# Edge gates for eight tiles at once, and a relation stage with three pairs of PSUM banks

### What does this kernel compute?

```python
# layer 1 (filter): the gate of every edge
gate = silu(edge_attr @ W1.T + b1) @ W2.T + b2          # 40 -> 48 -> 48
gate = gate + adapt_logit
msg  = gate * h[dst] * (cw * mj)[:, None]
agg  = segment_sum(msg, src)

# layer 2 (relations): one of eight weight pairs per edge
h1  = relu(einsum('ni,rij->nrj', inputs, weight1) + bias1)
h2  = einsum('nrj,rjo->nro', h1, weight2)
msg = h2[src, rel_type] * norm
agg = segment_sum(msg, dst)
x   = layernorm(x + relu(agg + bias2))
```

### What was edited?

- A gate now takes eight tiles: the attributes of two groups of four tiles stand one above the other on 80 partitions, the two weights stand as blocks on the diagonal of matrices of 80 x 96 and 97 x 96, and the results are copied back in tile order. There are 49 gates of this kind: 8 ahead of the counts, 6 ahead of the first ranking, one after every third unit of both rankings, 3 between them, and one last. Every load of attributes is of 80 partitions instead of 40.
- The one-hot of the partition is made against a line in float16 instead of float32.
- In the degrees and types loop the element products (`types(k - 1)`) are issued ahead of `degrees(k)`.
- The relation stage's products go to three pairs of banks in turn; x and h share one bank for their transposed parts, and the merge has one bank. VectorE's maxima are taken in single pairs with other work between them, the x parts are made a step earlier, the accumulator's additions go in two halves, and the merge's matrix products are issued behind the first product.

```diff
-        first, second = 10, 20
-        third = first + second + U
+        first, second, every = 8, 6, 3
+        third = first + second + U // every
+        fourth = third + 3
...
-                    v.tensor_scalar(poh[k % 2][:, i, :], c["lane"][:, :], st_["p"][:, t0 + i:t0 + i + 1], None,
+                    v.tensor_scalar(poh[k % 2][:, i, :], c["lane16"][:, :], st_["p"][:, t0 + i:t0 + i + 1], None,
...
-                if k < K:
-                    _, n = fours[k]
+                if k < U:
                     pe.wait_ge(attr_loaded[k % 2], 16 * (k // 2 + 1))
                     wait(pe, silued, k)
-                    t.matmul(ps[0:D, 6, 0:n * P], c["f1"][:, :], attr[k % 2][:, 0:n * P], start=True,
+                    t.matmul(ps[0:2 * D, 6, 0:FOUR * P], c["f1"][:, :], attr[k % 2][:, :], start=True,
                              stop=True).then_inc(hidden_mult, 1)
                 if k:
-                    _, n = fours[k - 1]
                     pe.wait_ge(silued, k)
                     wait(pe, gate_copied, k - 1)
-                    for i in range(n):
-                        last = t.matmul(ps[:, 7, i * D:(i + 1) * D], hidden[(k - 1) % 2][:, i * P:(i + 1) * P],
+                    for i in range(FOUR):
+                        last = t.matmul(ps[:, 7, i * 2 * D:(i + 1) * 2 * D], hidden[(k - 1) % 2][:, i * P:(i + 1) * P],
                                         c["f2"][:, :], start=True, stop=True)
                     last.then_inc(gate_mult, 1)
...
-                    if at is not None:
-                        gates(at + k)
+                    if k % every == every - 1 and at + k // every <= U:
+                        gates(at + k // every)
...
-            for k in range(third, K + 1):
+            for k in range(third, fourth):
                 gates(k)
-            search(1, None)
+            search(1, fourth)
+            for k in range(fourth + U // every, U + 1):
+                gates(k)
...
             for k in range(K):
-                degrees(k)
                 if k:
                     types(k - 1)
+                degrees(k)
...
+    def part_adds(self, dve, u, part):
+
+        j0, n = self.tiles[u]
+        W, half = self.W, STEP // 2
+        which = range(part * half, min((part + 1) * half, n))
+        _, at = self.nc.values_load_multi_w_load_instructions(
+            self.o.at[W][0:1, u, which[0]:which[-1] + 1], engines=[self.nc.vector.engine], min_val=0,
+            max_val=(NW - 1) * W, skip_runtime_bounds_check_because="windows are below NW by their making")
+        dve.wait_ge(self.main_summed, u + 1)
+        for i, window in zip(which, at):
+            done = (self.main_added, u + 1) if i == n - 1 else (self.added, (STEP - 1) * u + i + 1)
+            self.add(dve, self.acc[:, bass.ds(window, W)],
+                     PSUM_OF[self.nc][:, self.banks[u % 2], i * W:(i + 1) * W], *done)
...
-        wait(pe, self.main_added, u - 1)
+        wait(pe, self.main_added, u - 1 if self.banks[0] != self.banks[1] else u)
...
-        m = Merge(s, nc, c, order, W, acc, msgs, (6, 7), apart=False)
+        m = Merge(s, nc, c, order, W, acc, msgs, (7, 7), apart=False)
         units = ragged(NT, FOUR)
-        K, DEEP = len(units), 4
+        K, DEEP, PAIR = len(units), 5, 3
...
-            for i in range(-2, K + 1):
-                if i + 2 < K:
-                    high_x(i + 2)
+            for i in range(-3, K + 1):
+                if 0 <= i + 3 < K:
+                    high_x(i + 3)
+                if 0 <= i + 1 < K:
+                    take(xT, x_turned, first_at, xT_ready, i + 1)
                 if 0 <= i < K:
                     high_h(i)
-                if i + 2 < K:
-                    mid_x(i + 2)
-                if 0 <= i + 1 < K:
-                    take(xT, 4, x_turned, first_at, xT_ready, i + 1)
+                if 0 <= i + 3 < K:
+                    mid_x(i + 3)
                 if 0 <= i - 1 < K:
-                    take(hT, 5, h_turned, second_at, hT_ready, i - 1)
+                    take(hT, h_turned, second_at, hT_ready, i - 1)
...
+            for k in range(4):
+                mark(k)
+            for i in range(-3, K + 2):
                 if 0 <= i < K:
-                    choose_first(i)
-                if i + 2 < K:
-                    rest_x(i + 2)
-                if 0 <= i + 1 < K:
-                    low_x(i + 1)
+                    choose_first(i, 0)
                 if 0 <= i - 1 < K:
                     low_h(i - 1)
+                if 0 <= i < K:
+                    choose_first(i, 1)
+                if i >= 4 and (i - 4) // 2 < NU:
+                    m.part_adds(dve, (i - 4) // 2, i % 2)
                 if i >= 2:
-                    choose_second(i - 2)
+                    choose_second(i - 2, 0)
+                if 0 <= i + 3 < K:
+                    rest_x(i + 3)
+                if 0 <= i + 2 < K:
+                    low_x(i + 2)
+                if i >= 2:
+                    choose_second(i - 2, 1)
                 if 0 <= i < K:
                     rest_h(i)
                 if i >= 2:
                     message(i - 2)
-                if 0 <= i and 3 <= i + 3 < K:
-                    mark(i + 3)
-                if i >= 3 and i % 2 == 1:
+                if i >= 0 and i + 4 < K:
+                    mark(i + 4)
+                if i >= 3 and i % 2 == 1 and (i - 3) // 2 < NU:
                     m.main_hots(nc.vector, (i - 3) // 2)
-                if i >= 5 and i % 2 == 1:
-                    m.main_adds(dve, (i - 5) // 2)
-            done = (K + 1 - 5) // 2 + 1
-            for u in range(done, NU):
-                if u + 1 < NU and u + 1 > (K + 1 - 3) // 2:
-                    m.main_hots(nc.vector, u + 1)
-                m.main_adds(dve, u)
+            for u in range((K + 1 - 4) // 2 + 1, NU):
+                m.part_adds(dve, u, 0)
+                m.part_adds(dve, u, 1)
...
-                wait(pe, ready, k)
-                view = ps[0:KS, bank, :].bitcast(BF16)
+                wait(pe, ready, before)
+                view = ps[0:KS, 6, :].bitcast(BF16)
...
-                    wait(pe, chosen, x - 1)
+                    wait(pe, chosen, x - PAIR + 1)
                     for i in range(i0, i0 + n):
                         for r, (w, part) in enumerate(zip(weights, (0, 0, 1))):
-                            last = t.matmul(ps[:, 2 * (x % 2) + i - i0, 0:NK],
+                            last = t.matmul(ps[:, 2 * (x % PAIR) + i - i0, 0:NK],
...
-            for i in range(-2, K + 2):
+            for i in range(-1, K + 2):
                 if 0 <= i < K:
                     product(i, first_at, xT, xT_ready, ("r1a", "r1b", "r1c"))
-                if 0 <= i + 1 < K:
-                    pe.wait_ge(marked, 2 * DEEP + i + 2)
-                    turn(i + 1, 4, x_parted, xT_ready, x_turned)
-                if i >= 2:
-                    product(i - 2, second_at, hT, hT_ready, ("r2a", "r2b", "r2c"))
-                if 0 <= i - 1 < K:
-                    turn(i - 1, 5, h_parted, hT_ready, h_turned)
                 if i >= 4 and i % 2 == 0:
                     u = (i - 4) // 2
                     pe.wait_ge(written, min(2 * u + 2, K))
                     m.main_sums(pe, u)
+                if 0 <= i + 1 < K:
+                    pe.wait_ge(marked, 2 * DEEP + i + 2)
+                    turn(i + 1, x_parted, hT_ready, i - 1, x_turned)
+                if i >= 2:
+                    product(i - 2, second_at, hT, hT_ready, ("r2a", "r2b", "r2c"))
+                if 0 <= i - 1 < K:
+                    turn(i - 1, h_parted, xT_ready, min(i + 2, K), h_turned)
...
+        whole = np.zeros((P, NU * STEP, NA), a.dtype)
+        whole[:, :NT] = a
+        return whole.reshape(P, NU, 2, FOUR, NA).transpose(2, 4, 1, 3, 0).reshape(2 * NA, NU * FOUR * P)
```

More of the change, by code:

```diff
@@ L182, in load_constants @@
     c = {}
-    spec = dict(ident=[P, P], before=[P, P], ones=[P, P], spare=[P, 1], w0=[2 * (D + 1), 2 * D], f1=[NA, D],
-                f1b=[D, 1], f2=[D + 1, D],
+    spec = dict(ident=[P, P], before=[P, P], ones=[P, P], spare=[P, 1], w0=[2 * (D + 1), 2 * D], f1=[2 * NA, 2 * D],
+                f1b=[2 * D, 1], f2=[2 * D + 1, 2 * D],
                 gamma1=[P, D], beta1=[P, D], rb2=[P, D],
                 w3=[2 * (D + 1), 2 * D], gamma3=[P, D], beta3=[P, D], zline=[P, NZ],
-                rline=[P, NR], mean=[P, D], scale3=[P, D], upper=[P, P], lane=[P, P],
+                rline=[P, NR], mean=[P, D], scale3=[P, D], upper=[P, HI], lane=[P, P],
                 hline=[P, HI], lline=[P, LO], jcol=[P, 4])
@@ L192, in load_constants @@
     c["identb"] = keep.sb("identb", [P, P], BF16)
+    c["lane16"] = keep.sb("lane16", [P, P], F16)
     for name in ("r1a", "r1b", "r1c", "r2a", "r2b", "r2c"):
@@ L208, in load_constants @@
         block = ctx.enter_context(nc.Block())
-        loads = [("f1", d["f1"]), ("f1b", d["f1b"].unsqueeze(1)),
-                 ("embT", d["embT"]), ("adT", d["adT"]),
```

(90 more changed lines are left out.)

13 lines of the change are left out of this document (5 added, 8 removed).

### What did one profiled run look like?

How to read it: one execution, slowest core, us unless ns; L and a number is a source line. 1 busy time by engine, 2 the same in 40 slices (tenths; PEclk the granted TensorE clock), 3 DMA queues, 4 the chain that set the end, 5 groups by cost and what they waited for, 6 DMA issues and landing times. The chain is left out here.

```text
span 5656.9 us, 61270 instructions
## 1 busy us (share of the span) xinstructions
PE 3195.0 (56%) x18269; PEld 2526.8 (45%) x18269; DVE 3447.8 (61%) x8948; ACT 1093.4 (19%) x2473; POOL 2702.8 (48%) x2440
## 2 busy tenths in 40 slices
PE   4688585554266655355554426666666664666710
PEld 2355362222056654355554424444444654666710
DVE  4333676666444437767779966666666784444389
ACT  2123231111000002100015543333333010000211
POOL 0047877666477752477740027772000007776224
PEclk9999997656555555565555558888888555555555
DMA  1011011111411142122212211110000231111203
GB/s 29 26 29 29 24 18 25 35 35 33 153 18 19 19 20 88 62 40 39 39 31 48 50 40 20 20 20 6 1 1 1 90 113 21 19 19 18 69 25 111
DMA packets 296017, 212.83 MB, mean 38 GB/s; under 512 B 213670, under 2 KB 264824, under 8 KB 295712
## 3 DMA queue, kind: packets, MB, share of 16 engines
q1 hardware_dynamic: 151872, 90.45, 6.7%
q0 software_dynamic: 75072, 50.40, 5.7%
q10 hardware_dynamic: 68768, 68.25, 3.6%
HBM read 129.37 MB, written 79.43 MB: 37 GB/s over the span
## 5 line engine op out<-in xcount | busy, mean ns | idle before, releaser
L1061 POOL DMA_INDIRECT last_rows<-tmp_table,keep_take x391 | 426.0, 1089 | 934.2 <-SPq L1153 815.3
L1061 POOL DMA_INDIRECT l_rows<-tmp_table,keep_take x391 | 388.8, 994 | 564.9 <-POOLq L172 446.1
L519 POOL DMA_INDIRECT tmp_sorted<-sort_pay,sort_row x391 | 439.5, 1124 | 419.5 <-DVE sort_row L620 300.6
L1061 POOL DMA_INDIRECT gcn_rows<-tmp_table,keep_take x391 | 429.0, 1097 | 174.8 <-issue 118.9
L1061 POOL DMA_INDIRECT l_rows<-tmp_table,l_take x391 | 430.5, 1101 | 149.4 <-issue 118.8
L531 POOL DMA_INDIRECT tmp_sorted<-sort_cnt,sort_row x391 | 383.3, 980 | 189.9 <-issue 113.7
L598 DVE SCALAR_TENSOR_TENSOR sort_run<-psum,keep_before 128x128 f32<-128x128 f32 x782 | 172.5, 286 | 350.5 <-PE psum L761 350.5
L1419 PE MATMUL psum<-keep_identb,rel_parts 128*105 128x128 bf16 x1564 | 144.0, 245 | 399.2 <-issue 331.4
L1082 DVE TENSOR_TENSOR l_acc<-l_acc,psum 128x49 f32 (+2 forms) x1222 | 268.1, 219 | 164.8 <-PE psum L1125 8.9
L1344 DVE TENSOR_REDUCE rel_best<-psum 128x96 f32<-128x768 f32 x196 | 184.9, 956 | 238.6 <-PE psum L1429 238.6
L676 DVE SCALAR_TENSOR_TENSOR sort_run<-psum,sort_early 128x392 f32<-128x392 f32 x391 | 197.9, 562 | 217.0 <-PE psum L811 217.0
(11 more groups left out here) (328 smaller groups left out, 8936.9 us busy)
## 6 DMA issues: line engine op xcount, KB each, us to landing
flt_gate<-tmp_sorted SPq DMA_DIRECT2D x48, 208.0 KB, 2.4
tmp_table<-n_row ACTq DMA_DIRECT2D x14, 700.0 KB, 3.3
n_x<-tmp_table SPq DMA_DIRECT2D x28, 350.0 KB, 3.3
tmp_table<-sort_hot ACTq DMA_DIRECT2D x14, 686.0 KB, 4.2
sort_hot<-in_x ACTq DMA_DIRECT2D x14, 672.0 KB, 6.6
n_x<-in_x SPq DMA_DIRECT2D x14, 672.0 KB, 4.7
tmp_table<-l_acc ACTq DMA_DIRECT2D x28, 336.0 KB, 5.1
n_x<-tmp_table SPq DMA_DIRECT2D x28, 336.0 KB, 3.0
```

The costliest lines, as they stand in the source:

```text
L519: nc.gpsimd.indirect_dma_start(out=d["sorted"], in_=pay[:, t, :], in_offset=None, out_offset=bass.IndirectOffsetOnAxis(ap=row[0][:, t:t + ...
L1061: self.nc.gpsimd.indirect_dma_start(out=self.msgs[:, j * self.S:(j + 1) * self.S], out_offset=None, in_=table, in_offset=bass.IndirectOffs ...
```

### What were the times without the change?

| what | before |
|---|---|
| time, median of 3 | 5656.55 us |
| the profiled execution: its time, its span | 5658.85 us, 5656.9 us |
| busy: TensorE, VectorE, ScalarE, GpSimd | 3195.0, 3447.8, 1093.4, 2702.8 us |
| first ranking | 250 to 589 us |
| second ranking | 695 to 867 us |
| degrees and types | 870 to 1455 us |
| GpSimd's first scatter, last scatter | 343 us, 1473 us |
| scatters where nothing holds them | one every 1.27 us |
| relation stage | 3359 to 4378 us |

### What happened to the run time?

The edit saved 7.1% of the run time.

| what | before | after |
|---|---|---|
| time, medians of four runs | 5656.1 us | 5253.8 us (5250.58 to 5255.93) |
| ratio, 95% interval | | 0.9287 (0.927 to 0.9303) |
| the profiled execution: its time, its span | 5658.85, 5656.9 us | 5253.95, 5252.2 us |
| first ranking, second ranking (TensorE's products) | 253.5 to 580.1, 740.2 to 865.1 us | 170.3 to 339.6, 428.5 to 597.8 us |
| degrees and types | 870 to 1455 us | 602 to 1203 us |

The span lost 404.7 us: 225.3 up to the first gather, 176.4 between the first and the last transpose of the relation stage, and nearly nothing anywhere else.

What follows compares the result with a forecast made beforehand. The prediction held that in sorting and relation stage the engines wait for one another more than they work. 5656.6 - 190 (sorting) - 300 (relation stage) = 5167, stated as 5170 us, range 5070 to 5310.

Steps and rivals of the forecast that it cites:

- The last scatter: Sorting, type look-ups: GpSimd's scatters pace the stage at 1.27 us each, the last ending near 1282 us instead of 1473.
- A ranking with gates inside: Sorting: half as many gates of perhaps 4.6 us each, over both rankings, give about 5.0 us per unit, 245 us per ranking.
- 105 us "as before": Sorting: some 105 us between the two rankings, so the type look-ups start near 775 us instead of 870.
- The order of look-ups and degrees: Look-up loop: look-ups ahead of degrees and a cheaper one-hot bring 5.9 us per four tiles below GpSimd's 4 x 1.27 us.
- I take 7.2 us per step: Relation stage: 98 steps fall from 10.26 us each to 7.2 us, some waits and register loads included.
- Gain 98 x 3.06 = 300 us: Relation stage: 3.06 us saved on each of 98 steps, 300 us in all.
- VectorE's 6.5 us of work per step: Relation stage: VectorE works 605 of 960 us, 6.5 us per step; the rest goes in waits for products just asked for.
- the gathers' 5.1 us: Relation stage: the gathers take 5.1 us per four tiles and don't hold the stage.
- About half a microsecond of wait: Relation stage: one PSUM bank for the merge keeps about half a microsecond of wait.
- three pairs of banks and the interleaved order hide them: Relation stage: three pairs of banks and the interleaved order hide VectorE's waits for products just asked for.
- The granted clock, forecast to rise from 0.83: Relation stage, TensorE: clock of 0.83 should rise, since it was 1.00 in the ranking with TensorE 88% busy, low at pauses.
- The way to slower: Relation stage: denser products halve the clock, 100 us more; if scatters also begin no earlier, 5760 us; chance of slower 0.03.

### Why was the prediction right, and where it missed?

**The outcome.** 5170 us were forecast (5070 to 5310), 5253.8 measured, from 5656.1. Two causes, shown apart: with the new relation stage alone the kernel took 5486.9 us, 172 less than the kernel before in the same timing (5659.1), and the new sorting stage on top of it gave the other 233. Both came, as forecast, from waits between engines and not from less work: VectorE's busy time in the relation stage hardly moved (636 and 621 us), and its waits for the products there fell from 323.0 to 84.1 us. The sorting gained more than forecast and the relation stage less. The total lies in the range also because these two misses, 35 us and 124 us, have opposite signs.

**Sorting: the gain was forecast as 190 us and was 225.** The forecast said that fewer, spread gates would let the first ranking start as its tables are ready, and that GpSimd's scatters would then pace the stage. That held: with eight gates put back ahead of the first ranking the first scatter started 41.4 us later and the kernel took 42.6 us more. The last scatter was forecast for 1282 us and came at 1287.9. The 225 us are three parts: the first scatter came 123.4 us earlier (at 218.5 and not 341.9 us), the second order's scatters took 60.6 us less (510.4 and not 571.0), and the gap from the last scatter to the next stage's first gather fell from 57.8 to 16.2 us. This last part the forecast left out: the next stage's table was built beside the last scatters instead of behind them.

**Sorting: a misread base, and luck.** A ranking with gates inside was forecast at 245 us and took 169.3. The forecast took the stretch from 695 to 867 us for a ranking without gates, 172 us. That stretch opens with the last eight gates of the kernel before, one every 6.7 us; the ranking in it runs from 740.2 to 865.1 us, 125 us, and VectorE, whose tables were ready at 669.1, waited 74.3 us for it. A unit of the changed ranking takes TensorE 2.26 us and a gate 3.6: 49 x 2.26 + 16 x 3.6 = 168 us. Between the rankings the forecast put 105 us "as before"; before it was 160 us (580.1 to 740.2), and after it 88.9. So the look-ups began at 602 us and not at 775. That this did not spoil the forecast is luck. It let the second order's scatters start with the look-ups, at 785 us; they started at 777.5, because the first order's, ahead of them in GpSimd's queue, lasted until then. The early look-ups brought nothing at that point.

**The order of look-ups and degrees** was forecast to take the loop below GpSimd's pace. With this order and the float16 line, beside the new relation stage, the kernel took 5380.9 instead of 5486.9 us: 106 us. With both taken back in the changed kernel it took 53 us more, of which only 11 show at the last scatter; most of the rest comes from the table, built behind the loop. The new gates account for what is left, 127 us on top of the new loop (5380.9 to 5253.8) and 180 us without it (5486.9 to 5307.2). The order and the float16 line were not tried apart.

**Relation stage: the step that failed.** "I take 7.2 us per step", and with it "Gain 98 x 3.06 = 300 us": the step took 8.46 us and the gain was 176. VectorE's 6.5 us of work per step were right (6.34 measured), and no wait for the gathers' 5.1 us shows. "About half a microsecond of wait" for the merge was wrong: VectorE waited 1.57 us per step for the merge's sums and for the products behind them (75.6 and 78.0 us in all); 0.18 us were other waits and 0.38 the rest. Of "three pairs of banks and the interleaved order hide them" the first half was wrong. The third pair lets TensorE run ahead of VectorE to the merge's products, which need a one-hot that VectorE makes at the end of the step. There TensorE stands 2.1 us on average, 46 times, and comes back at half its clock: 3.62 us for the merge's products instead of 1.96. With two pairs of banks, as before, in the new order the kernel took 5132.2 us and the step 7.2 us: the order without the third pair took the steps from 1005.5 to 705.0 us; with the merge's products at the end of the step, the additions one step later and three pairs, 5111.6 us and 6.9 us. In both the pause ahead of the merge was 0.8 us. So about 7.2 us were within reach of the new order, though not with all that the forecast counted on, and the third pair with the merge's products where the change puts them cost 122 us. The granted clock, forecast to rise from 0.83, was 0.80, and 0.97 and 0.98 in those two kernels. What three pairs would do in the old order was not tried, nor which piece of the new order brings how much.

**The way to slower** that the forecast named was a clock at half through denser products. It did not come about: in the rankings TensorE was at work for 98 to 99% of the time and the granted clock was 1.00. In the relation stage the clock did fall, behind pauses. The forecast's reason for a rise, that the clock was high where TensorE was busiest, did not hold either: the busy share was 86% at a clock of 0.80 in the changed kernel and 87% at 0.97 with two pairs. The page "TensorE: Matmul & The Clock Gate" of the Trainium skill says in its section "A second HAM failure mode: psum-queue depth-cycling" that short, frequent idle times between groups of products make the clock swing between its two levels. This case's traces agree in part: the clock swung with a pause of 2.1 us every second step, but 138 pauses ahead of the merge and the products, 69.5 us in all, left it at 0.97.

### What carries over to other kernels?

When an engine's queue runs through two stages in a row, find its first instruction: here 41.4 us at GpSimd's first scatter came out as 42.6 us at the end, while look-ups that began 173 us earlier than forecast did not start the second order's scatters any sooner. A deeper buffer for a producer helps only if nothing further down its own queue waits for the consumer. Otherwise it trades many short waits for one long one; on TensorE the long one was harmless as a wait, since the awaited one-hot came when it came, and costly in clock, since the products behind it took nearly twice as long. And before a stretch of a trace is taken as the price of something, look at which instructions it holds: here 172 us "without gates" held eight gates and 125 us of ranking.

### What did the runs show of the hardware?

A product in float32 with 128 weight columns cost the same for 96 moving columns as for 48 (415 and 414 ns mean, and 414 ns for both in the first rankings, where the granted clock was 1.00; 3.88 us per gate for eight tiles against 3.86 for four). A float16 line instead of a float32 one brought an element one-hot of 128 columns only from 290 to 258 ns.

GpSimd's scatters stand still beside some work of VectorE. In the changed kernel's timelines, GpSimd first, VectorE below:

```profile
374.85 26.37 POOL L528 DMA_INDIRECT tmp_sorted<-sort_pay,sort_row  x1 [0.30 <-issue]
401.53 27.27 POOL L528 DMA_INDIRECT tmp_sorted<-sort_pay,sort_row  x1 [0.30 <-issue]
```

```profile
374.08 13.21 DVE L586 TENSOR_TENSOR_SCAN sort_run<-sort_mask,sort_cnt 25x6272 f32<-25x6272 bf16 x1
387.32 13.79 DVE L591 CAST sort_ab<-sort_run 25x6256 bf16<-25x6256 f32 x1
401.15 27.31 DVE L593 TENSOR_TENSOR sort_ab<-sort_run,sort_ab 25x6256 bf16<-25x6256 f32 x1
```

Two scatters of usually 0.97 us took 26.37 and 27.27 us and ended within 0.4 us of VectorE's instructions, the first only behind two of them in a row. The same happens before the change (26.37 and 27.38 us). This is 52 of the 61 us by which the first order's scatters exceed 391 x 1.27 us (558 and not 497); most of the rest are nine scatters of 1.1 to 3.3 us between 345 and 364 us, beside VectorE's one-hots. The page "SBUF — State Buffer" of the Trainium skill, section "SBUF: two separate sides", says that GpSimd cannot write the descriptors of its transfers while VectorE runs an instruction in a two-port mode, which locks the ports that the two share. The same section counts a VectorE instruction with two inputs in SBUF as a holder of the ports only against GpSimd work that reads SBUF. The trace agrees in that the scatters, which read their records and row numbers in SBUF, waited to the end of VectorE's instructions; which port or mode held them no run here shows. These 52 us lie on the path through GpSimd's first scatter, and no run here took them away.
